# Three reorderings on VectorE and ScalarE in a graph attention layer: low part before row statistics, value copies before exponentials, last reciprocals before the transposed x

## The edit

On VectorE, the subtraction for the low part of the attention output of graph 0 (`attn_lo(i, 0)`) is issued before the four graphs' row statistics of the next group instead of behind them. On ScalarE, the copies of the values of graphs 0 and 1 are issued before all exponentials, and that of graph 2 behind the first four heads' exponentials. On VectorE, the reciprocals of graph 3 are issued before the low part of the transposed x (`lo_T`), and the block transpose of graph 2 behind both of them.

```diff
@@ ScalarE, softmax(i)
+                value(i, 0)
+                value(i, 1)
                 exps(i, 0, 0)
-                value(i, 0)
+                value(i, 2)
                 exps(i, 0, 1)
-                value(i, 1)
                 exps(i, 1, 0)
-                value(i, 2)
                 exps(i, 1, 1)
@@ VectorE
-            def softmax_end(i):
+            def last_inverses(i):
                 inverse(i, 3, 0)
-                prob_squares(i, 2)
                 inverse(i, 3, 1)
@@ VectorE, cycle(i)
                 prob_squares(i, 3)
+                attn_lo(i, 0)
                 for j in range(G):
                     ln1_stats(i + 1, j)
-                attn_lo(i, 0)
                 rsqrt(0, i + 1)
...
                 softmax(i + 1, m)
+                last_inverses(i + 1)
                 lo_T(i, x2T_lo, x2T_hi, X2T, x2T_hi_ok, x2T_lo_ok)
                 end(m, 2)
-                softmax_end(i + 1)
+                prob_squares(i + 1, 2)
                 end(m, 3)
@@ VectorE, first_cycle()
-                softmax_end(0)
+                last_inverses(0)
+                prob_squares(0, 2)
...
                 softmax(1, None)
+                last_inverses(1)
                 lo_T(0, x2T_lo, x2T_hi, X2T, x2T_hi_ok, x2T_lo_ok)
-                softmax_end(1)
+                prob_squares(1, 2)
```

## The computation

```python
nx = _layernorm(x, ln1_g, ln1_b)
q, k, v = nx @ Wq + bq, nx @ Wk + bk, nx @ Wv + bv      # 8 heads of 32
scores = jnp.einsum('bqhd,bkhd->bhqk', q, k) / np.sqrt(HEAD_DIM)
scores = jnp.where(adj_mask[:, None, :, :], scores, NEG)
attn = jax.nn.softmax(scores, axis=-1)
out = jnp.einsum('bhqk,bkhd->bqhd', attn, v).reshape(B, S, H)
x = x + out @ Wo + bo
nx = _layernorm(x, ln2_g, ln2_b)
x = x + jax.nn.gelu(nx @ W1 + b1, approximate=False) @ W2 + b2
```

## Where the time went without the edit

| | |
|---|---|
| median of 3 runs | 878.05 us (866.03 to 880.48) |
| profiled execution | 875.98 us, span 874.2 us |
| granted TensorE clock, mean | 0.904 |
| TensorE busy | 747.1 us (85%) |
| VectorE busy | 472.9 us (54%) |
| ScalarE busy | 509.4 us (58%) |
| GpSimd busy | 456.3 us (52%) |
| chain that ended last | PE 52%, DVE 14%, DMA 11%, ACT 8% |

### Profiler output for the unedited kernel

One profiled execution on the slowest core, in us unless ns is written; L12 is line 12 of the kernel. 1 busy time (PEld: TensorE's weight loads), 2 busy tenths in 40 slices (PEclk: granted clock), 3 DMA queues, 4 the chain that ended last, 5 costly groups with the idle time before them and its releaser, 6 DMA issues.

```text
span 874.2 us, 19635 instructions
## 1 busy us (share of the span) xinstructions
PE 747.1 (85%) x5820; PEld 635.5 (73%) x5820; DVE 472.9 (54%) x2147; ACT 509.4 (58%) x1560; POOL 456.3 (52%) x508
## 2 busy tenths in 40 slices
PE   4647588888899888888988888899888889888988
PEld 4545478677687867777786877878677787867787
DVE  4553655647565565647455564645556464554530
ACT  3431666555756756574666657466655746665623
POOL 2340664644746464564737356473735646373644
PEclk9757698989999999999999898998989899898999
DMA  8044341615335161624424162442516244250610
GB/s 234 2 121 124 80 142 49 204 39 158 109 102 153 42 197 39 189 78 132 135 77 151 40 197 68 132 135 67 161 39 194 73 132 135 59 169 12 188 53 25
DMA packets 86546, 96.99 MB, mean 111 GB/s; under 512 B 18432, under 2 KB 78080, under 8 KB 86528
## 3 DMA queue, kind: packets, MB, share of 16 engines
q1 hardware_dynamic: 83440, 96.63, 36.9%
q10 hardware_dynamic: 3088, 0.14, 0.3%
HBM read 54.80 MB, written 41.94 MB: 111 GB/s over the span
## 4 chain that ended last, share of the span: by engine, by line
PE 52%; DVE 14%; DMA 11%; ACT 8%; issue 7%; SPq 6%; POOL 1%; DVEq 1%; ACTq 0%; POOLq 0%
PE ps L278 32%; DMA blocks_dram<-prob_blocks 10%; ACT prob L548 5%; SPq L208 5%; DVE prob L715 4%; PE ps L334 4%; PE ps L349 4%; PE ps L380 3%; PE ps L382 3%; PE ps L381 3%; DVE st L662 3%; DVE prob_blocks L732 2%; PE ps L285 2%; ACT kT L536 1%; ACT v_sb L542 1%
## 5 line engine op out<-in xcount | busy, mean ns | idle before, releaser
L548 ACT ACTIVATE prob<-prob,row_min 128x128 f32<-128x128 f32 x512 | 198.7, 391 | 100.6 <-DVE row_min L715 100.6
L962 POOL TENSOR_TENSOR prob<-prob,inv_sum 128x512 f32<-128x512 f32 x128 | 133.2, 1042 | 213.3 <-DVE inv_sum L723 208.9
L973 POOL TENSOR_TENSOR h_lo<-prob,h_hi 128x512 fp32r<-128x512 f32 x128 | 162.3, 1296 | 92.3 <-ACT h_hi L566 91.6
L380 PE MATMUL ps<-w_hi,h_hi 128*128 128x256 f32 x512 | 156.0, 305 | 0.5 <-DVE x L747 0.5
L382 PE MATMUL ps<-w_hi,h_lo 128*128 128x256 f32 x512 | 152.5, 298 | 0.1
L381 PE MATMUL ps<-w_lo,h_hi 128*128 128x256 f32 x512 | 152.5, 298 | 0.0
L715 DVE CUSTOM_DVE_ANT_0 prob<-ps,mask 128x128 f32<-128x128 f32 x512 | 112.2, 284 | 47.6 <-PE ps L334 47.6
L278 PE MATMUL ps<-x2T_hi,w_hi 128*128 128x512 f32 x256 | 112.3, 438 | 6.7 <-ACT x2T_hi L530 6.7
L554 ACT CAST oT_hi<-ps 128x256 fp32r<-128x256 f32 x64 | 23.9, 373 | 149.9 <-PE ps L349 149.9
L380 PEld LDWEIGHTS ps<-w_hi,h_hi 128*128 128x128 f32 x512 | 106.9, 209 | 2.7 <-DVE x L747 0.7
L381 PEld LDWEIGHTS ps<-w_lo,h_hi 128*128 128x128 f32 x512 | 106.0, 207 | 0.0
(11 more groups left out here) (85 smaller groups left out, 1511.0 us busy)
## 6 DMA issues: line engine op xcount, KB each, us to landing
blocks_dram<-prob_blocks SPq DMA_DIRECT2D x256, 128.0 KB, 3.0
pT<-blocks_dram SPq DMA_DIRECT2D x64, 512.0 KB, 3.8
x_in<-in_x SPq DMA_DIRECT2D x16, 512.0 KB, 3.7
x_res<-in_x SPq DMA_DIRECT2D x32, 256.0 KB, 3.5
out<-y_out SPq DMA_DIRECT2D x64, 128.0 KB, 3.6
pT<-in_L_gnn_W SPq DMA_DIRECT2D x2, 1024.0 KB, 10.1
adj_in<-in_adj SPq DMA_DIRECT2D x16, 64.0 KB, 3.3
stage_a<-in_L_gnn_Wq SPq DMA_DIRECT2D x1, 256.0 KB, 5.5
```

The source lines that it names most:

```text
L380: pe.matmul(ps[:, bank, 0:H], h_hi[:, f, rows], w2_hi[:, f, :], start=(f == 0), stop=False)
L548: last = act.activation(prob[:, j, h, :], prob[:, j, h, :], ACT.Exp, bias=row_min[:, j, h:h + 1], scale=-1.0, accum_out=row_sum[:, j, h:h ...
L962: nc.gpsimd.tensor_tensor(prob[:, j, hs, :], prob[:, j, hs, :], inv_sum[:, j, hs].unsqueeze(2).broadcast_to([P, R, S]), ALU.mult).then_inc ...
L973: nc.gpsimd.tensor_tensor(h_lo[:, f, :], h_f32[:, f, :], h_hi[:, f, :], ALU.subtract).then_inc(h_lo_ok, 1)
```

## Forecast, written ahead of the run

TensorE, busy for 85% of the span, was taken as the limit, its standstills being what counts. 3.8 less 1.0 gives 2.8 us a round, about 43 us over 14 rounds and two stages outside: 878 to 835 us, range 818 to 860.

## Timing with the edit

The kernel now needs 5.7% less time.

The changed kernel takes 821.18 us (median of 4 runs, 819.96 to 824.03) against 873.47 us for the kernel before (median of 4, 866.03 to 880.48). The ratio is 0.9433 with a 95% interval from 0.9343 to 0.9523, so it is faster by 5.7%. The profiled execution took 821.87 us, its span is 820.1 us, against 875.98 and 874.2 us.

A forecast was written before the change was run, and what follows sets the result against it.

The forecast's parts named there:

- the stop: TensorE's wait for the value copies before the down products: 3.0 us a round, plus some 1.7 us lost at clock 0.54.
- The price on ScalarE: Table load of 1.28 us moves behind the second copy; exponentials start about 1.4 us later, first transpose still 3.8 us earlier.
- The rival: Exponentials, not TensorE, set the pace; their 1.4 us later start is paid every round: 898 us; slower by over 2%, 0.05.
- The low part ahead of the statistics: Graph 0's residual waits for VectorE's whole chain in either order: yields nothing, may cost about 1 us of clock.
- The reciprocals: Issuing them early on VectorE was said to have slack; no size was given.
- The sum: 3.8 less 1.0 is 2.8 us a round; 14 rounds and two stages outside give about 43 us, 878 to 835 us.
- The term of the copies: Value copies ahead of the exponentials on ScalarE bring the first transpose some 3.8 us earlier each round.
- the deduction of 1.0 us for the low part: Taken off each round because a longer TensorE stop before the residual of graph 0 may cost about 1 us of clock.
- 2.1 us a round of waiting for oT_lo: TensorE's 35.6 us in 18 waits for oT_lo, spread over 14 loop rounds and two softmax stages outside.

## Review

### Why the prediction was right

**The cause.** The gain comes from the copies of the values. With them alone moved ahead of the exponentials the kernel took 814.2 us against 876.6 us, 62 us less, and with them alone put back the changed kernel took 887.6 us. In the kernel before, the product of the third graph's values had to wait until ScalarE, busy with the first exponentials, had emptied its PSUM bank.

**TensorE as the limit, and the two parts of the gain.** The prediction said that the stop costs twice: as a wait of 3.0 us a round, and as about 1.7 us of work done at a lower clock behind it. Both hold. The wait for v_sb, 47.7 us in all, vanished, and TensorE starts the scores of the last two graphs 6.54 us after those of the first two instead of 11.37, 4.8 us sooner. With TensorE kept busy by idle products during the stop, and the wait left where it was, the kernel took 848.4 us, 28 us less, or 2.0 us a round: the granted clock of the first down products rose from 0.54 to 1.00. The Trainium skill, "TensorE: Matmul & The Clock Gate", section "What's actually happening", says that TensorE is throttled unless recent activity releases it. By that rule, the trace agrees: in the kernel before the granted clock was 1.00 of full speed from 437.0 to 441.0 us and 0.50 from 441.5 to 444.5 us (2.4 and 1.2 GHz), and the lower level follows TensorE's stops of 2.22 and 0.83 us.

**The price on ScalarE.** The prediction put the table load of 1.28 us behind the second copy, the exponentials 1.4 us later, and the first transpose still 3.8 us earlier. Measured: the load starts at 416.28, right behind the copy, and the first exponential right behind it at 417.57, 3.80 us after the scores instead of 2.35. The stretch from scores to first transpose fell from 14.46 to 10.91 us in the round read, by 3.55, and from 14.77 to 10.90 us in the mean of 13 rounds, by 3.9. With the load put ahead of the copies that stretch fell by another 1.43 us, so load and exponentials now set its pace. They do not set that of the whole round: of the 1.4 us the round kept 0.2 us, and the kernel took 814.9 us, 6.3 us less. The rival, by which the exponentials' later start of 1.4 us makes the kernel slower in every round, had the delay right and the outcome wrong, because VectorE had been held for 3.90 us by the down products and ScalarE behind it for 4.33 us by the maxima; the exponentials now run without that break. The Trainium skill, "ScalarE: Activation LUTs", section "What ACT_TABLE_LOAD costs", gives about 1283 ns for the load and about 1380 ns more for a drain. The trace agrees on the load (1.28 us); no such drain shows, since the copy starts at 415.89 and takes 0.37 us, the load starts at 416.28 and the exponential at 417.57.

**The low part ahead of the statistics.** The prediction said that it brings nothing, since the residual waits for the same VectorE work in either order, and may cost 1 us a round in clock. The direction held, the size was too large: put back alone, the kernel took 814.2 instead of 821.2 us, so the move costs 7 us in all, not 14. And the cost lies elsewhere. 4.8 us of it fall in the loop's first round (50.98 against 46.16 us), where VectorE waits 1.88 us for ScalarE's high part before it may start the statistics; the prediction counted VectorE's chain as if its inputs were always there. In the other 13 rounds it is 0.2 us. With the low part moved, TensorE stops for 2.7 us ahead of the second graph's attention and has the lower clock behind it. With it behind the statistics the stop of 3.0 us comes ahead of the projection, and the products there have the lower clock: they hold the attention back until 437.27 us, 1.2 us after the residual for which it waits was ready (436.05). So the attention of the second graph starts 1.0 us earlier with the low part moved (6.76 instead of 7.79 us after the fourth transpose), and the stretch from it to the next scores is 1.25 us longer (19.00 instead of 17.75).

**The reciprocals.** The prediction gave them slack. With the low part put back and the reciprocals still moved the kernel took 814.2 us, as with the copies alone (814.2 us).

**The sum.** It forecast 3.8 us for the copies less 1.0 us for the low part, 2.8 us a round, and 43 us in all; measured are 3.6 us a round (50.74 to 47.11) and 52 us between the medians (873.47 to 821.18). The term of the copies was about right: with them alone moved the mean round fell by 4.1 us (50.74 to 46.63) and the kernel by 62 us, where 3.8 us a round with as much again outside the loop make 57. The mis-sized term is the deduction of 1.0 us for the low part, which measured 0.5 us a round in the mean of all 14. Both misses go the same way, so the time came out 14 us below the 835 forecast. (The prediction's 2.1 us a round of waiting for oT_lo should be 2.2, 35.6 us over 16 stages; the sum does not use it.)

**What the prediction left out.** In the kernel before, an operation of VectorE on four columns, the first of the chain of small operations that gives the inverse roots and that the residual waits for, takes 0.71 to 0.95 us in 13 of the 14 rounds, in the round read 0.72 us, until GpSimd's operation beside it is done. In the changed kernel GpSimd's comes earlier, beside the statistics, and the same operation takes 0.17 us. The two lines of the kernel before:

```profile
463.18 1.28 POOL L973 TENSOR_TENSOR h_lo<-prob,h_hi 128x512 fp32r<-128x512 f32 x1 [1.38 <-ACT h_hi L566]
...
463.76 0.72 DVE L678 TENSOR_SCALAR rs_var_eps<-mv 128x4 f32<-128x4 f32 x1
```

Over the whole span these operations took 13.4 us before and 6.2 us after. It is the copies that do this: with them alone moved the operations took 5.3 us, with them alone put back 13.1 us. How much of the kernel's time this yields no run isolates.

### What to carry to other kernels

A short copy that frees a PSUM bank belongs ahead of long work on the same engine, when TensorE has nothing else to do until the bank is free; count the stop twice, as a wait and as the slower products behind it. A move that shortens one stop is worth nothing when the same engine's chain ends at the same time: ask what TensorE waits for next. And where the next thing in the way is small, as the table load here, look at the whole round before counting on it: 1.43 us taken out of one stretch were worth 0.2 us a round. Before an operation is moved forward, look at when its input arrives in the odd rounds, the first above all, and what the engine would have done meanwhile.

### What the runs showed of the hardware

The lower clock does not follow every equal stop. In the changed kernel TensorE stops for over 2.7 us ahead of the second graph's attention, in one round until 442.04 us and in the next until 489.22 us. The four microseconds behind each, by engine and clock:

```profile
442.00:446.00 4.00, 3.96 (x28) 3.31 (x29) 1.03 (x3) 3.19 (x6) 2.28 (x3) 0.65 0.84 285
489.40:493.40 4.00, 4.00 (x34) 3.08 (x26) 1.84 (x6) 3.41 (x7) 2.50 (x4) 1.00 0.83 279
```

The first got 0.65, the second 1.00, and the round with the second is 1.65 us shorter (45.62 against 47.27). The stops are alike, 2.70 to 2.73 us in each of the second to the fourteenth round. The clock in the four microseconds behind them was, in order, 1.00, 0.57, 0.62, 0.67, 1.00, 0.58, 0.65, 1.00, 0.57, 0.61, 0.67, 1.00, 0.58: it rises from round to round until one is spared, and starts again. The four spared rounds are the four short ones. The Trainium skill, "TensorE: Matmul & The Clock Gate", section "What's actually happening", says that the gate's watch on activity runs freely, not in step with the kernel. Stops that are alike and end differently, in such an order, agree with that.

A short operation of VectorE can last until a GpSimd operation that runs beside it is done: 0.72 us (463.76 to 464.48) beside an h_lo that ended at 464.46, 0.66 us (434.47 to 435.13) beside one that ended at 435.10, and 0.95 us (109.44 to 110.39) beside one that ended at 110.36, where 0.17 us is usual. All three are the same operation, with one input from SBUF. The row statistics beside an h_lo that ran from 438.10 to 439.39 us took no longer than elsewhere, 0.40 and 0.39 us. The Trainium skill, "GPSIMD Engine Reference", section "1. Specifications", says that the two engines share their interfaces to SBUF and contend when VectorE works in a two-port mode or with two inputs from SBUF; the ends of the operations agree with that, but the mode of these is not seen in a trace.
